# A transformer layer in fp32 on one core: feed-forward in parts of 128 rows, and a new order around the start of each head

### What is the reference?

```python
x_seq = x.reshape(8, 900, 512)
q, k, v = heads(x_seq @ w_q + b_q), heads(x_seq @ w_k + b_k), heads(x_seq @ w_v + b_v)
bias = (dist_bias[dist_idx] + dir_bias[dir_idx]).transpose(2, 0, 1)
scores = einsum('bhid,bhjd->bhij', q, k) / sqrt(64)
attn = softmax(scores + bias[None])
ctx = merge_heads(einsum('bhij,bhjd->bhid', attn, v))
attn_out = layer_norm(ctx @ w_o + b_o + x_seq, ln1_g, ln1_b)
h = gelu(attn_out @ w1 + b1, approximate=False)
out = layer_norm(h @ w2 + b2 + attn_out, ln2_g, ln2_b)
```

### What does the change do?

In the feed-forward a tile holds 3 x 128 rows in place of 3 x 120, so that 18 full tiles and a last one of 3 x 96 rows take the place of 20. The rows that it handles at the end have their own size (`part_rows`). Two small buffers come to lie in a part of `res` that is not yet used, and the second layer norm and the taking of the turned context are spread over the steps in another way. In the attention the second score pass is cut in two functions. At a head's first tile (but not at head 0) the next head's rough scores and a weighing come between the two, and VectorE's first maximum comes ahead of its first bias. In head 0 the rough scores come ahead of the projection, whose steps are earlier by one, as are the next image's projections in head 7; the order of the rough scores among the values changes; x of the next image is loaded in head 4 in place of head 5, its splitting begins earlier, and its projection waits for one half of it at a time. Below is the core of the diff; the other edits pass the row count to the instructions of the feed-forward.

```diff
@@ -262,18 +262,19 @@
         LAG = 3
-        PROJECT = {(0, 0): (0, 1, (0, 1)), (0, 2): (1, 1, (0,)), (0, 3): (1, 1, (1,)),
+        PROJECT = {(0, 0): (0, 1, (0, 1)), (0, 1): (1, 1, (0,)), (0, 2): (1, 1, (1,)),
                    (1, 1): (0, 2, (0,)), (1, 2): (0, 2, (1,)), (2, 1): (1, 2, (0,)), (2, 2): (1, 2, (1,)),
                    (3, 1): (0, 3, (0,)), (3, 2): (0, 3, (1,)), (4, 1): (1, 3, (0,)), (4, 2): (1, 3, (1,)),
-                   (7, 4): (0, 4, (0,)), (7, 5): (0, 4, (1,)), (7, 6): (1, 4, (0,)), (7, 7): (1, 4, (1,))}
+                   (7, 2): (0, 4, (0,)), (7, 3): (0, 4, (1,)), (7, 5): (1, 4, (0,)), (7, 6): (1, 4, (1,))}
         FILLING = [((), (0,)), ((), (1,)), ((2,), (3,)), ((4,), (5,)), ((), (6,)), ((), (7,)), ((), ()), ((), ())]
         EVEN = [((), (0,)), ((1,), (2,)), ((3,), (4,)), ((), (5,)), ((), (6,)), ((), (7,)), ((), ()), ((), ())]
         ODD = [((), ()), ((0,), (1,)), ((2,), (3,)), ((), (4,)), ((), (5,)), ((), (6,)), ((), (7,)), ((), ())]
         PLAIN = [((), (0,)), ((), (1,)), ((), (2,)), ((), (3,)), ((), (4,)), ((5,), (6,)), ((), (7,)), ((), ())]
         FIRST = [FILLING, ODD, EVEN, ODD, EVEN, PLAIN, PLAIN, [((), ())] * TILES]
-        FIRST_V = [(), (0,), (1, 2), (3,), (4,), (5, 6), (7,), ()]
+        FIRST_V = [(), (0,), (1, 2), (), (3, 4), (5,), (6, 7), ()]
         LATE_V = [1, 2, 0, 0, 0, 0, 0, 0]
         K_EVEN, Q_BOTH, K_ODD = range(3)
@@ -282,8 +283,8 @@
                  (4, 3): (3, K_EVEN), (4, 5): (3, Q_BOTH), (4, 6): (3, K_ODD)}
         LOWER = {(0, 5): (1, K_EVEN), (1, 1): (1, Q_BOTH), (1, 2): (1, K_ODD),
                  (2, 4): (2, K_EVEN), (3, 1): (2, Q_BOTH), (3, 2): (2, K_ODD),
-                 (4, 4): (3, K_EVEN), (5, 1): (3, Q_BOTH), (5, 2): (3, K_ODD)}
-        UPPER_X = {(5, 3): 0, (5, 6): 1, (6, 2): 2, (6, 4): 3}
+                 (4, 4): (3, K_EVEN), (4, 7): (3, Q_BOTH), (5, 1): (3, K_ODD)}
+        UPPER_X = {(5, 1): 0, (5, 3): 1, (5, 6): 2, (6, 2): 3}
         LOWER_X = {(6, 7): 0, (7, 0): 1, (7, 1): 2, (7, 2): 3}
@@ -291,28 +292,38 @@
         def image_order():
             for t in range(TILES):
+                if t == 1:
+                    yield "staged", PROJECTIONS + 1
+                early = FIRST_V[t][:1] if t and t % 2 == 0 and t > 2 else ()
+                for i in early:
+                    yield "F", i
                 if t % 2 == 0:
                     yield "V", t // 2
-                if t == 1:
-                    yield "staged", PROJECTIONS + 1
-                for i in FIRST_V[t]:
+                for i in FIRST_V[t][len(early):]:
                     yield "F", i
             yield "T", 0
             for h in range(NH):
                 for t in range(TILES):
+                    first = FIRST[h][t][0] + FIRST[h][t][1]
+                    ahead = t == 0 or h == 0 and t < LAG
                     yield "S", TILES * h + t
-                    if (h, t - 2) in PROJECT and 1 in PROJECT[h, t - 2][2]:
+                    for i in first if ahead else ():
+                        yield "F", TILES * (h + 1) + i
+                    if (h, t) == (0, 1):
+                        yield "staged", 2
+                    elif (h, t - 2) in PROJECT and 1 in PROJECT[h, t - 2][2] and (h, t - 2) != (0, 0):
                         yield "staged", 2 * PROJECT[h, t - 2][1] + PROJECT[h, t - 2][0]
                     if (h, t) in PROJECT and 0 in PROJECT[h, t][2]:
                         yield "J", 2 * PROJECT[h, t][1] + PROJECT[h, t][0]
                     if t == TILES - 1 and h + 1 < NH:
                         yield "T", h + 1
-                    for i in FIRST[h][t][0] + FIRST[h][t][1]:
+                    for i in first if not ahead else ():
                         yield "F", TILES * (h + 1) + i
-        HELD, AFTER = {("J", PROJECTIONS + 1): 2}, {}
-        free = [0, 1]
+        HELD, AFTER = {("J", PROJECTIONS): 1, ("J", PROJECTIONS + 1): 1}, {}
+        free = [0, 2]
         last = [None, None, None]
         for kind, n in image_order():
             if kind == "staged":
@@ -432,7 +443,7 @@
                         if h == 2 or h == 4 and has_next:
                             sp.wait_ge(qk_ready, b * PROJECTIONS + (h + 3))
                             load_weights(0, h // 2 + 2)
-                        if h == 5 and has_next:
+                        if h == 4 and has_next:
                             sp.wait_ge(qk_ready, b * PROJECTIONS + PROJECTIONS)
                             load_weights(1, PAIRS)
                             with sp.Fori(0, KC) as k:
@@ -654,23 +665,27 @@
                                             ALU.subtract).then_inc(x_split, 1)
                 def values(b):
-                    for t in range(TILES):
+                    for t in range(TILES - 1):
                         take_v(b, t)
                         for i in FIRST_V[t]:
                             first_max(b, 0, i)
-                    spread_max(b, 0)
                 dve.wait_ge(small_landed, 48)
                 values(0)
                 def image(b, has_next):
+                    take_v(b, TILES - 1)
+                    spread_max(b, 0)
                     for h in range(NH):
                         for t in range(TILES):
+                            first = FIRST[h][t][0] + FIRST[h][t][1]
+                            for i in first if t == 0 and h else ():
+                                first_max(b, h + 1, i)
                             add_bias(b, h, t)
                             if t == TILES - 1 and h + 1 < NH:
                                 spread_max(b, h + 1)
-                            before, after = FIRST[h][t]
-                            for i in before + after:
+                            for i in first if t or not h else ():
                                 first_max(b, h + 1, i)
                             if has_next and (h, t) in LOWER_X:
                                 lower_x(b, LOWER_X[h, t])
@@ -741,16 +756,20 @@
                     nc.tensor.matmul(ring[HELD["T", h]][0:TILES, 0, 0:TILE], maxima[:, :], ident[:, :], start=True, stop=True)\
                       .then_inc(turned, 1)
-                def scores(b, h, t):
+                def upper_scores(b, h, t):
                     s, m, i = h % 2, tile_rows(t), TILES * h + t
                     if t == 0:
                         pe.wait_ge(packed[s], b * (PAIRS * PACKS) + (h // 2 + 1) * PACKS)
                     freed(b, "S", i)
+                    for n in range(2):
+                        nc.tensor.matmul(ring[HELD["S", i]][0:m, n, 0:HALF], k_hilo[:, s, t * TILE:t * TILE + m],
+                                         q_hi2[:, s, n * HALF:(n + 1) * HALF], start=True, stop=False)
+                def lower_scores(b, h, t):
+                    s, m, i = h % 2, tile_rows(t), TILES * h + t
                     out = ring[HELD["S", i]]
-                    for n in range(2):
-                        nc.tensor.matmul(out[0:m, n, 0:HALF], k_hilo[:, s, t * TILE:t * TILE + m],
-                                         q_hi2[:, s, n * HALF:(n + 1) * HALF], start=True, stop=False)
                     if t == 0:
                         pe.wait_ge(max_spread, b * NH + (h + 1))
                     for n in range(2):
@@ -783,26 +802,41 @@
                             weigh_values(*late.pop(0))
                         for i in FIRST_V[t]:
                             first_scores(b, 0, i)
+                def project_step(b, h, t, has_next):
+                    i, c, parts = PROJECT.get((h, t), (None, None, ()))
+                    if c is not None and (c < PAIRS or has_next):
+                        if (i, c) == (0, PAIRS):
+                            pe.wait_ge(x_split, b * KC + KC // 2 * (max(parts) + 1))
+                        if 0 in parts:
+                            freed(b, "J", 2 * c + i)
+                        project(b + c // PAIRS, i, c % PAIRS, parts)
+                def image(b, has_next):
                     turn_max(b, 0)
-                def image(b, has_next):
                     late = []
                     for h in range(NH):
                         for t in range(TILES):
                             before, after = FIRST[h][t]
-                            scores(b, h, t)
+                            upper_scores(b, h, t)
+                            if t == 0 and h:
+                                for j in before + after:
+                                    first_scores(b, h + 1, j)
+                                weigh_values(*late.pop(0))
+                                lower_scores(b, h, t)
+                                late.append((b, h, t))
+                                continue
+                            lower_scores(b, h, t)
                             late.append((b, h, t))
-                            i, c, parts = PROJECT.get((h, t), (None, None, ()))
-                            if c is not None and (c < PAIRS or has_next):
-                                if 0 in parts:
```

(104 more changed lines are left out.)

59 lines of the change are left out of this document (33 added, 26 removed).

### What does the profiler show before the change?

The page is one execution under the profiler, slowest core; times in us unless marked ns, Lnnn a source line. Parts: engine busy times, 40 slices in busy tenths (PEclk is TensorE's granted clock), DMA queues, the critical chain, the costliest instruction groups (busy, mean ns, idle before and its releaser), DMA issues. The chain is left out here.

```text
span 3651.6 us, 49891 instructions
## 1 busy us (share of the span) xinstructions
PE 3398.9 (93%) x16274; PEld 2695.7 (74%) x16274; DVE 1941.5 (53%) x3088; ACT 1709.4 (47%) x2243; POOL 1937.0 (53%) x1158
## 2 busy tenths in 40 slices
PE   5999999999999999999999489999999999999997
PEld 3666767766766667677676378888888888888886
DVE  2665674765756756747667444433444334443443
ACT  2564674664656746746647433222333223332232
POOL 2675785775766857757758524343343433434331
PEclk9999999999999999999999799999999999999999
DMA  6652453443533524434534411111111111111110
GB/s 181 113 145 73 100 126 86 107 119 85 135 94 79 141 73 108 117 88 106 126 90 97 143 48 41 41 40 40 32 40 40 40 40 32 40 40 41 40 32 17
DMA packets 126946, 290.42 MB, mean 80 GB/s; under 512 B 33808, under 2 KB 58640, under 8 KB 125656
## 3 DMA queue, kind: packets, MB, share of 16 engines
q1 hardware_dynamic: 120988, 268.97, 30.3%
q10 hardware_dynamic: 5776, 19.17, 2.0%
HBM read 165.33 MB, written 36.08 MB: 55 GB/s over the span
## 5 line engine op out<-in xcount | busy, mean ns | idle before, releaser
L476 POOL TENSOR_TENSOR p_lo<-probs,p_hi 120x900 fp32r<-120x900 f32 (+1 forms) x512 | 1087.9, 2140 | 485.0 <-ACT p_hi L549 369.2
L632 DVE CUSTOM_DVE_ANT_0 st<-st,bias 120x900 f32<-120x900 f32 x512 | 562.5, 1105 | 344.0 <-PE st L734 340.2
L647 DVE TENSOR_TENSOR probs<-st,bias 120x900 f32<-120x900 f32 (+1 forms) x512 | 558.3, 1091 | 218.1 <-PE st L757 129.9
L1099 ACT ACTIVATE g<-h_ps,b_col 128x360 f32<-128x360 f32 x320 | 179.5, 561 | 1023.2 <-PE h_ps L1280 1023.2
L546 ACT ACTIVATE probs<-probs 120x900 f32<-120x900 f32 (+1 forms) x512 | 486.1, 949 | 248.9 <-DVE probs L647 246.5
L1177 DVE TENSOR_TENSOR h_lo<-g,h_hi 128x360 fp32r<-128x360 f32 x320 | 192.2, 600 | 747.8 <-ACT h_hi L1104 747.8
L549 ACT ACTIVATE p_hi<-probs 120x900 fp32r<-120x900 f32 (+1 forms) x512 | 490.5, 958 | 49.2 <-ACT probs L546 3.0
L1280 PE MATMUL h_ps<-parts_hi,w_hi 128*128 128x360 f32 x1280 | 418.2, 327 | 4.9 <-issue 4.9
L1280 PE MATMUL h_ps<-parts_hi,w_lo 128*128 128x360 f32 x1280 | 419.3, 328 | 0.0
L1280 PE MATMUL h_ps<-parts_lo,w_hi 128*128 128x360 f32 x1280 | 416.8, 326 | 0.0
L943 POOL TENSOR_TENSOR res<-res,g_row 120x512 f32<-120x512 f32 x117 | 159.7, 1392 | 464.2 <-PE z_ps L1269 446.3
(11 more groups left out here) (99 smaller groups left out, 5352.9 us busy)
## 6 DMA issues: line engine op xcount, KB each, us to landing
bias<-skew SPq DMA_DIRECT2D x256, 210.9 KB, 4.8
w_qk<-qk_weights SPq DMA_DIRECT2D x64, 512.0 KB, 6.0
q_hi<-q_hi SPq DMA_DIRECT2D x128, 225.0 KB, 3.9
x_lo<-x_t SPq DMA_DIRECT2D x32, 450.0 KB, 6.7
k_hilo<-k_padded SPq DMA_DIRECT2D x64, 225.0 KB, 2.8
k_hi<-k_padded SPq DMA_DIRECT2D x64, 225.0 KB, 4.6
k_hilo<-qk_lo SPq DMA_DIRECT2D x64, 225.0 KB, 4.7
q_lom<-qk_lo SPq DMA_DIRECT2D x64, 225.0 KB, 4.9
```

The costliest lines, as they stand in the source:

```text
L476: nc.gpsimd.tensor_tensor(p_lo[0:m, s % LO_RING], probs[0:m, s % FULL_RING], p_hi[0:m, s % HI_RING].bitcast(F32), ALU.subtract).then_inc(l ...
L632: nc.vector.tensor_tensor_reduce(a, a, window(h, TILE, top), 1.0, -3e38, ALU.add, ALU.max, maxima[:, t:t + 1]).then_inc(maxed, 1)
L647: nc.vector.tensor_tensor(halves(probs[0:m, s % FULL_RING, :]), ring[HELD["S", s]][0:m, :, 0:HALF], window(h, m, top), ALU.add).then_inc(b ...
```

### How fast was the old version?

| | |
|---|---|
| time, median of 3 runs (range) | 3645.92 us (3645.69 to 3653.78) |
| the profiled execution's own time | 3653.36 us |
| its span | 3651.6 us |
| mean granted TensorE clock, share of full | 0.981 |
| TensorE matmul busy | 3398.9 us, 93% of the span |
| VectorE / ScalarE / GpSimd busy | 53% / 47% / 53% |
| attention, 350 to 2080 us: TensorE / VectorE / ScalarE / GpSimd busy | 1604 / 1103 / 1065 / 1180 us of 1730 |
| feed-forward, 2200 to 3600 us: the same | 1383 / 578 / 419 / 514 us of 1400 |

### Did it help?

Faster: a run takes 3.0% less time than it did.

| | before | after |
|---|---|---|
| median (range), 4 runs each | 3649.35 us (3645.69 to 3653.78) | 3537.65 us (3534.50 to 3542.58) |
| ratio, 95% interval | | 0.9695 (0.9677 to 0.9713) |
| the profiled execution's own time / span | 3653.36 / 3651.6 us | 3542.58 / 3540.9 us |
| attention: start of the last weighing | 2050.7 us | 1993.2 us (-57.5) |
| from there to the first output projection | 48.2 us | 49.2 us (+1.0) |

The last row adds (1 - granted clock) x 10 us over slices of 10 us; the clock that TensorE is granted is at full speed (2.4 GHz) or at half (1.2 GHz).

What follows compares the result with a forecast made beforehand. The prediction took TensorE to bound both stages. From 3646 us it took 42 us for the feed-forward's matmuls and 29 us for the attention, giving 3575 us, range 3554 to 3600.

Steps and rivals of the forecast that it cites:

- The feed-forward's matmuls: Feed-forward, `narrow` and output projection: three parts fewer remove 180 matmuls of 0.233 us, 42 us; `widen` gains nothing.
- The wait for `h_lo`: Feed-forward: TensorE's wait for `h_lo`, 17 us in all, was expected to stay at about that.
- The hidden stand: Attention, each head but the first: matmuls put between cover TensorE's 0.67 us stand for spread maxima, 38 us, counted as 26.
- the weighing would come too soon for GpSimd: Attention: weighing starts about 1 us sooner, so more wait for GpSimd's `p_lo`, now 3.1 us an image.
- head 0's projections: Attention, head 0: evening the projections was expected to gain a few us, 3 us in the sum.
- The way to the other side: Feed-forward: wider ScalarE and VectorE chain late in each of 304 steps, 0.26 us each, 79 us, ending about 3654; slower 0.02.

### Why was the prediction right in direction and wrong in size?

The main cause of the measured 112 us: TensorE is the limit throughout (busy for 1772 of 1880 us of the attention before, 1802 of 1880 after), and the change took time from it in two places of nearly equal weight, 54 us in the feed-forward and 57.5 us in the attention. In the feed-forward 180 matmuls went (41.4 us for the wider parts alone), and the new spread of VectorE's work took away waits for the lower part of `h` (12.8 us); in the attention five groups of edits each took away 6 to 15 us of stands (stretches in which TensorE does nothing) and of stretches at half clock.

**The feed-forward's matmuls: right.** The prediction counted 180 matmuls of 512 columns at 0.233 us, 42 us, with nothing gained in the matmuls that stream the tokens. With 128 rows, but the layer norm's work in its old steps, the feed-forward was 41.4 us shorter, and matmuls still cost 0.46 ns a column. That the two numbers meet so closely is in part chance: 3.6 of the 41.4 us are shorter waits, which leaves nearer 38 for the matmuls.

**The wait for `h_lo`: mis-sized.** The prediction left it at about 17 us, and had the new spread of the norm as a danger (two parts' moments in one step; it wrote tiles). It fell to 3.1 us, and putting the old spread back cost 12.8 us of the feed-forward. The trace before held most of the answer: in one step of a tile VectorE put the roots and the normalising, 6.5 us, ahead of the next `h_lo`, which makes 11.2 of the 17.4 us of waits, and the change cut that run in two. The rest stood near the taking of the turned context, which the change spreads too.

**The hidden stand: the step that failed.** The prediction took the stand for the spread maxima, 38 us, as the attention's main term and counted 26 us for it after `p_lo`. The stand did go (38.4 to 4.0 us), but with that order alone put back the kernel lost only 7.6 us (3545.26 against 3537.65 us). What was hidden turned into other losses: 13.9 us for `p_lo`, 12.4 us in which a projection waits for VectorE to read its buffer, 5.5 us for `ctx_sb`, and 10 us more of missing clock. That the weighing would come too soon for GpSimd was seen; that the later bias would hold up the next projection, and that one stand of 1.5 us can send the clock to half, was not.

**The other edits: the larger miss.** The prediction gave 3 us to head 0's projections and, without a reason, nothing to the rest. By the start of the last weighing they gave 51 of the attention's 57.5 us:
- The turn of the first head's maxima moved behind the loop's jump. TensorE had stood 2.2 to 2.7 us at the start of images 2 to 7, to which the loop jumps back, with nothing to wait for. With the turn put back the stand returned at the same six places (19.0 us), and the kernel took 3560.06 in place of 3537.65 us, part of it by a lower granted clock (0.980 to 0.984 against 0.985 or 0.986); with the weighing also in its old order the same step was worth 15.4 us. That the jump itself takes the time, and runs under queued matmuls when no wait stands ahead of it, fits but isn't shown by a record. The Trainium skill, on the page "Runtime: NRT & Kernel Launch", under "Instruction fetch mechanics", says that a taken branch out of the loaded window waits for a fetch. The stand's place agrees, at 2.8 to 3.5 us in six images of the kernel with the turn put back; that a fetch takes this time no run shows.
- The next image's projections one or two tiles earlier in head 7, with x loaded and split earlier: 11.2 us of time when done alone on the kernel before. Half the missing clock went with it, some 12 us of it at the start of head 6, behind a shorter wait for `p_lo` in head 5.
- The order of the rough scores among the values: 9.2 us of time.
- The new order in head 0: about 12 us, by difference. The new order of buffers and VectorE's own move behind the loop's jump are in it; none of these was run alone.

**The clock.** The prediction had no term for it. Over 100 to 1980 us, 28.9 us of full clock were missing before and 13.6 after; in the two traces the falls came during a stand of 1.5 to 2.7 us, or within some two us of its end, or at two shorter ones close together (0.8 to 1.2 us and 0.5 to 0.9 us). These are single traces, and the clock differs from run to run: over a whole execution it was 0.977 to 0.985, at the median 0.982, in 13 runs of the kernel before, and 0.985 or 0.986 in the four runs after. At 0.003 of some 3600 us that is 11 us, near the 15 of the traces. In the attention the listed waits fell by 34 us and the missing clock by 15 us, 49 of 57.5; the rest was not settled (the first pair of matmuls after a stand takes some 0.1 us longer, 0.67 in place of 0.57).

The way to the other side, `h_lo` late in each step, didn't come: 6 waits are left in 304 steps, 3.1 us.

### What carries over to other kernels?

A stand of the limiting engine is worth what is left after the work that fills it has met its own producers: follow each operand of the filling work back to its engine before the stand is put into the sum. Edits that look like bookkeeping, such as on which side of a loop's jump a wait lies, or one tile more or less between projections, have to be priced one by one from the waits; here they gave 51 us and the named piece 6. Where one engine is the limit, look also for the longest run of work that a helper puts ahead of its next hand-over: cutting 6.5 us of it in two, with the taking of the turned context spread too, gave 13 us.

### What did the runs show of the hardware?

- TensorE's granted clock can fall to half at a single stand of about 1.5 us. In the kernel before, at a stand of 1.46 us for `ctx_sb`, where TensorE had last stood at 283 us, for 0.64 us:

```profile
290.42 0.57 PE L757 MATMUL st<-q_lom,k_hi 72*120 72x450 f32 x2
292.45 1.01 PE L771 MATMUL ct<-p_hi,v_hi 120*65 120x450 f32 x2 [1.46 <-ACT ctx_sb L563]
293.26 0.95 PE L771 MATMUL ct<-p_hi,v_lo 120*65 120x450 f32 x2
294.01 0.95 PE L775 MATMUL ct<-p_lo,v_hi 120*65 120x450 f32 x2
```

  The clock was at 0.5 from about 291.8 us, while the stand still lasted, to 298.5 us, and pairs of matmuls started 0.75 us apart in place of 0.41. Not every such stand does it: this one came seven times in the kernel before, and the clock fell at four of them; with head 7's piece alone a stand of 1.1 us for `x_lo`, the lower part of x, came seven times, with four falls too. The stands for the maxima, 64 of up to 0.7 us in the kernel with the weighing put back, went with 3.4 us of missing clock in all: here many short stands cost less clock than a few long ones.
- The times of one kernel spread with its granted clock. Of 13 runs of the kernel before, the shortest took 3638.53 us at a mean clock of 0.985 and the longest 3667.32 us at 0.977; 0.008 of 3650 us is 29 us, the whole difference.
- The cost of these fp32r matmuls was proportional to their columns: 0.176 us for 384, 0.233 us for 512, and 0.133 us for the 288 of the last tile (twelve in 1.60 us).
